# A six-layer transformer block: packed expert weights loaded earlier, one adder changed for the last expert, the second accumulator read earlier, another order of the first loads

### Which function is being tuned?

```python
x = x + L0_xattn(layernorm(x), ctx_1024)            # 16 heads of 64
x = x + L0_attn(layernorm(x))                       # rotary positions
x = x + L0_ffn(layernorm(x))                        # weights quantised to -1, 0, 1
x = x + L1_xattn(ctx, ctx, layernorm(x), mask)      # 16x16 projection for each head
x = x + L1_attn(layernorm(x))                       # alibi
x = x + L1_ffn(layernorm(x))                        # the experts:

idx = top_k(sigmoid(X @ gate_w.T) + bias, 4)        # w: the chosen scores, normalised
xe = zeros((32, 256, 256)).at[eid, pos].add(X rows)
h = silu(xe @ W1) * (xe @ W3)
out = sum over the 4 experts of a token of w * (h @ W2)
out = out + silu(X @ sw1.T) * (X @ sw3.T) @ sw2.T
```

### What does the change do?

The first loads: the weights of L0_ffn are loaded behind the context of the first tile, into other buffers, and VectorE sums and quantises them in pieces between the score stages of tile 0. The 24 small loads of `diag` become one array that the host builds. For tile 0 alone the scores take turns in two PSUM banks. TensorE does 64 small multiplications before its first stage, and some of the `warm` multiplications in the run-out become more.

The experts: the host packs W1, W3 and W2 of an expert into rows of 1536 bytes. All 32 are loaded in the run-out of the tiles, each into a place of its own, and the loop over the experts loads only the rows, now two consecutive rows of `expert_in` to a partition. The last expert adds into `out` and so waits for expert 30; `out_odd` is read as soon as expert 29 is added, and `out` after expert 31; each of the eight pieces has buffers of its own.

```diff
-        diag = setup.cut(3, P)
-        diag_loads = [(diag[HD * h:HD * h + HD, n, HD * h:HD * h + HD], a["L1_xattn_W" + k])
-                      for n, k in enumerate("qkv") for h in range(P // HD)]
+        diag = const_for_setup([3, P], a["L1_xattn_Wqkv"])
...
             load_x(Tile(0))
-            for dst, src in raw_loads:
-                sp.dma_start(dst, src).then_inc(s_raw, 16)
             for dst, src in first:
                 sp.dma_start(dst, src).then_inc(s_first, 16)
             load_context(Tile(0))
+            for dst, src in raw_loads:
+                sp.dma_start(dst, src).then_inc(s_raw, 16)
             for dst, src in once:
                 sp.dma_start(dst, src).then_inc(s_once, 16)
-            sp.wait_ge(s_setup_pool, 2)
-            for dst, src in diag_loads:
-                sp.dma_start(dst, src).then_inc(s_diag, 16)
...
+        def adder(e):
+            return 0 if e.c == E - 1 else e.c % ADDERS
...
             def load_weights(e):
-                p = e.par
-                if e.back(2).exists:
-                    sp.wait_ge(ex_weights.sem, ex_weights.at(e.back(2), 0))
-                sp.dma_start(ex_w13[:, p, :, 0:EI], a["L1_ffn_W1"][bass.ts(e.c, D), :].rearrange("(c p) n -> p c n", p=P)
-                             ).then_inc(ex_w_in[p], 16)
-                sp.dma_start(ex_w13[:, p, :, EI:], a["L1_ffn_W3"][bass.ts(e.c, D), :].rearrange("(c p) n -> p c n", p=P)
-                             ).then_inc(ex_w_in[p], 16)
-                sp.dma_start(ex_w2[:, p], a["L1_ffn_W2"][bass.ts(e.c, EI), :]).then_inc(ex_w_in[p], 16)
+                sp.dma_start(ex_w[e.c], a["expert_weights"][bass.ts(e.c, P), :]).then_inc(ex_w_in[e.c >= EARLY], 16)
...
                 if t.c == TILES + 1:
                     sp.wait_ge(tail.sem, tail.at(Tile(TILES - 1), "x1"))
-                    load_weights(Tile(0))
-                    load_weights(Tile(1))
+                    for n in range(EARLY):
+                        load_weights(Tile(n))
+                if t.c == TILES + 2:
+                    sp.wait_ge(ffn.sem, ffn.at(Tile(TILES - 1), "added"))
+                    for n in range(EARLY, E):
+                        load_weights(Tile(n))
...
-                sp.dma_start(ex_x[n], expert_in[bass.ts(e.c, CAP), :].rearrange("(k p) d -> p k d", p=P)
+                sp.dma_start(ex_x[n], expert_in[bass.ts(e.c, CAP), :].rearrange("(p k) d -> p k d", p=P)
...
-            for n in range(ADDERS):
-                sp.wait_ge(ex_added[n], 16 * KC * (E // ADDERS))
...
+            sp.wait_ge(ex_added[1], added(Tile(E - 3)))
             for n in range(TILES // 4):
-                load_sum(n)
+                sp.dma_start(sum_odd[n], out_odd[bass.ts(n, 4 * P), :].rearrange("(p r) d -> p (r d)", p=P)
+                             ).then_inc(sum_odd_in, 16)
+            sp.wait_ge(ex_added[0], added(Tile(E - 1)))
+            for n in range(TILES // 4):
+                sp.dma_start(sum_out[n], a["out"][bass.ts(n, 4 * P), :].rearrange("(p r) d -> p (r d)", p=P)
+                             ).then_inc(sum_out_in[n], 16)
...
             def late():
                 pe.wait_ge(s_once, 16 * len(once))
-                pe.wait_ge(s_diag, 16 * len(diag_loads))
+                pe.wait_ge(s_setup_dve, 5)
...
-                if e.back(ADDERS).exists:
-                    pool.wait_ge(ex_added[e.c % ADDERS], added(e.back(ADDERS)))
+                same = e.back(1 if e.c == E - 1 else ADDERS)
+                if same.exists:
+                    pool.wait_ge(ex_added[adder(e)], added(same))
...
             def a_s(t, u):
                 dve.wait_ge(scores_ps.sem, scores_ps.at(t, u))
...
+                if t.c == 0 and u < 2:
+                    sum_weights(u)
+                if t.c == 0 and u == 3:
+                    weight_scales()
+                if t.c == 0 and u >= 4:
+                    quantise_weights(u - 4)
...
-    2:c_wo 2:m_xt 2:m_gu 0:f_xt 0:f_up 0:warm.16 2:m_out
+    2:c_wo 2:m_xt 2:m_gu 0:f_xt 0:f_up 0:warm.22 2:m_out
...
-    0:c_wo 0:warm.9 0:m_xt 0:m_gu 0:warm.13 0:m_out 0:warm.45
+    0:c_wo 0:warm.9 0:m_xt 0:m_gu 0:warm.22 0:m_out 0:warm.45
```

More of the change, by code:

```diff
@@ L160 @@
     0:a_tr.6 1:f_up 2:d_av.2 0:a_z.6 2:d_s.3 3:m_xt 0:a_tr.7 0:a_v.0 0:a_z.7 3:m_gu 0:a_v.1 0:a_y 2:d_tr.6
-    2:d_tr.7 2:d_av.3 1:f_ht 2:d_r 1:f_down 3:m_out 2:d_o 0:warm.7 0:b_xt 0:b_qkv 0:warm.9 1:d_xt 2:c_xt 1:d_g
+    2:d_tr.7 2:d_av.3 1:f_ht 2:d_r 1:f_down 3:m_out 2:d_o 0:warm.7 0:b_xt 0:b_qkv 0:warm.16 1:d_xt 2:c_xt 1:d_g
     2:c_qkv 1:d_s.0 0:b_qkt 0:warm.5 0:b_s 1:d_tr.0 2:c_s 1:d_tr.1 1:d_av.0 0:b_tr 1:d_s.1 0:b_av 1:d_tr.2
     0:b_aot 0:b_wo 1:d_tr.3 0:warm.4 2:c_tr 1:d_av.1 1:d_s.2 2:c_av 1:d_tr.4 2:c_aot 1:d_tr.5 2:c_wo 1:d_av.2
-    1:d_s.3 2:m_xt 2:m_gu 0:f_xt 0:f_up 0:warm.16 2:m_out 1:d_tr.6 1:d_tr.7 1:d_av.3 1:d_r 0:warm.4 1:d_o
+    1:d_s.3 2:m_xt 2:m_gu 0:f_xt 0:f_up 0:warm.22 2:m_out 1:d_tr.6 1:d_tr.7 1:d_av.3 1:d_r 0:warm.4 1:d_o
     0:warm.7 0:f_ht 0:warm.3 1:c_xt 0:f_down 1:c_qkv 0:warm.3 0:d_xt 0:d_g 1:c_s 0:d_s.0 0:d_s.1 0:warm.4
     0:d_tr.0 0:d_tr.1 0:warm.4 1:c_tr 0:d_av.0 1:c_av 0:d_s.2 0:d_tr.2 1:c_aot 0:d_tr.3 1:c_wo 0:d_av.1 0:d_s.3
-    0:d_tr.4 1:m_xt 1:m_gu 0:d_tr.5 0:d_av.2 0:warm.4 0:d_tr.6 0:warm.12 1:m_out 0:d_tr.7 0:d_av.3 0:d_r
-    0:warm.4 0:d_o 0:warm.10 0:c_xt 0:c_qkv 0:warm.8 0:c_s 0:warm.16 0:c_tr 0:warm.2 0:c_av 0:warm.4 0:c_aot
-    0:c_wo 0:warm.9 0:m_xt 0:m_gu 0:warm.13 0:m_out 0:warm.45
+    0:d_tr.4 1:m_xt 1:m_gu 0:d_tr.5 0:d_av.2 0:warm.4 0:d_tr.6 0:warm.16 1:m_out 0:d_tr.7 0:d_av.3 0:d_r
+    0:warm.4 0:d_o 0:warm.13 0:c_xt 0:c_qkv 0:warm.8 0:c_s 0:warm.19 0:c_tr 0:warm.2 0:c_av 0:warm.4 0:c_aot
+    0:c_wo 0:warm.9 0:m_xt 0:m_gu 0:warm.22 0:m_out 0:warm.45
 """)
@@ L358, in build @@
         down_w = sb("down_w", [P, FF // P, D], BF16)
-        wsum = sb("wsum", [P, 2])
+        wsum = sb("wsum", [P, 2, 2])
         wmean = sb("wmean", [P, 2])
@@ L377, in build @@
         smA = sb("smA", [P, 2, 3, 2])
[L379 to L382, removed]
         xb = sb("xb", [P, 2, D])
@@ L442, in build @@
         part = sb("part", [P, 2, D])
-        s_once, s_diag, s_zero = sem("s_once"), sem("s_diag"), sem("s_zero")
+        up_raw = [prD[:].rearrange("p u k n -> p (u k n)"), prTD[:].rearrange("p u s k n -> p (u s k n)")]
+        down_raw = [prB[:].rearrange("p g c n -> p (g c n)"), prTC[:].rearrange("p g c n -> p (g c n)")]
+        for half in range(2):
+            raw_loads.append((up_raw[half], a["L0_ffn_w1T"][half * P:(half + 1) * P, :]))
+            raw_loads.append((down_raw[half].rearrange("p (c n) -> p c n", n=D),
+                              chunked(a["L0_ffn_w2T"][half * (FF // 2):(half + 1) * (FF // 2), :])))
+        s_once, s_zero = sem("s_once"), sem("s_zero")
         s_first, s_raw = sem("s_first"), sem("s_raw")
@@ L457, in build, with places @@
         ex_xT, ex_h = late.cut(2, DC, CAP), late.cut(2, 2, CAP)
-        late = Area(cx[:].rearrange("p u k d -> p (u k d)"))
-        ex_w13, ex_w2 = late.cut(2, DC, 2 * EI, dt=BF16), late.cut(2, D, dt=BF16)
+        raw_rest = late
+        PACKED = (DC * 2 * EI + D) // 2
+        flat2 = lambda t: t[:].rearrange("p a b -> p (a b)")
+        free_early = [(raw[:, raw_rest.at:], raw.shape[1] - raw_rest.at), (cx[:].rearrange("p u k d -> p (u k d)"), 4 * KC * D),
+                      (flat2(wo), PAIRS * D)]
+        free_late = [(flat2(wqkv_b), DC * 3 * D), (sq[:], FF), (hid[:], FF), (hq[:].bitcast(F32), FF // 2),
+                     (prB[:].rearrange("p g c n -> p (g c n)"), FF), (down_w[:].rearrange("p c n -> p (c n)").bitcast(F32), FF),
+                     (flat2(wo_b), DC * D), (norm2[:], FF), (qkB[:], 2 * D)]
+        def places(buffers):
+            return [b[:, n * PACKED:(n + 1) * PACKED].bitcast(BF16) for b, size in buffers for n in range(size // PACKED)]
+        EARLY = len(places(free_early))
+        ex_w = (places(free_early) + places(free_late))[:E]
+        assert len(ex_w) == E
         late_rows = [Area(w[:].rearrange("p c n -> p (c n)")) for w in (wq, wkT)]
@@ L472, in masked_set @@
             return [psD[:, 0], psD[:, 1]], prD, prTD
[L474 to L478, removed]
+        halves = lambda buffer: [buffer[:, 0:4 * D], buffer[:, 4 * D:8 * D]]
+        sum_odd = (halves(raw[:, raw_rest.at:]) + halves(cx[:].rearrange("p u k d -> p (u k d)")) + halves(flat2(wo))
+                   + [sq[:], hid[:]])
+        sum_out = (halves(flat2(wv)) + halves(flat2(wq)) + halves(flat2(wkT))
+                   + halves(cxT[:].rearrange("p u c b k -> p (u c b k)")))
+        sum_odd_in, sum_stored = sem("sum_odd_in"), sem("sum_stored")
+        sum_out_in = [sem(f"sum_out_in{n}") for n in range(TILES // 4)]
         sum_done = sem("sum_done")
@@ L488, in build, with scores_bank @@
         scores_ps = Signal(sem("scores_ps"), UNITS)
+        def scores_bank(t, u):
+            return psB[:, 0, :] if t.c == 0 and u % 2 else psS[:]
         neg_max = Signal(sem("neg_max"), UNITS)
```

(96 more changed lines are left out.)

26 lines of the change are left out of this document (10 added, 16 removed).

### What does the profiler show before the change?

One profiled execution on the slowest core, in us unless ns is written; L12 is line 12 of the kernel. 1 busy time (PEld: TensorE's weight loads), 2 busy tenths in 40 slices (PEclk: granted clock), 3 DMA queues, 4 the chain that ended last, 5 costly groups with the idle time before them and its releaser, 6 DMA issues.

```text
span 2993.7 us, 60215 instructions
## 1 busy us (share of the span) xinstructions
PE 2842.6 (95%) x23625; PEld 2303.9 (77%) x23625; DVE 1974.0 (66%) x5687; ACT 1819.6 (61%) x4740; POOL 564.8 (19%) x620
## 2 busy tenths in 40 slices
PE   6899999999999999999999999999999999987872
PEld 4778888888888888888888888888888888864562
DVE  3346667676666766767666676676766667666584
ACT  3466666666676666666667666666666666654241
POOL 0001111111111111111111111111111111112373
PEclk9999999999999999999999999999999999999996
DMA  7301211111001111111100111111110011000398
GB/s 247 98 20 66 71 44 44 41 39 35 26 19 40 39 38 38 38 38 38 33 20 22 37 37 37 37 37 37 37 33 16 26 36 37 21 21 26 85 179 225
DMA packets 150059, 153.99 MB, mean 51 GB/s; under 512 B 34169, under 2 KB 143927, under 8 KB 148976
## 3 DMA queue, kind: packets, MB, share of 16 engines
q1 hardware_dynamic: 133264, 133.37, 14.2%
q0 software_dynamic: 15360, 12.57, 2.7%
q10 hardware_dynamic: 1152, 4.19, 0.3%
HBM read 129.14 MB, written 49.91 MB: 60 GB/s over the span
## 4 chain that ended last, share of the span: by engine, by line
PE 87%; DMA 4%; DVE 3%; SPq 2%; issue 2%; POOL 2%; ACT 1%; POOLq 0%; DVEq 0%
PE psS L679 25%; PE psW L679 19%; PE psC L679 12%; PE psB L679 9%; PE psD L679 9%; PE psW L762 4%; PE psD L943 4%; DMA out_odd<-wv,wkT 1%; PE psC L823 1%; PE psB L823 1%; PE psB L696 1%; SPq L578 1%; PE psC L696 1%; DMA cxT<-out_odd 1%; DMA out_x<-wv,wq 1%
## 5 line engine op out<-in xcount | busy, mean ns | idle before, releaser
L679 PE MATMUL psS<-cxT,qk 128*128 128x256 f32 x2048 | 493.0, 384 | 1.8 <-ACT prA L1092 1.8
L679 PE MATMUL psW<-prTA,cx 128*128 128x256 f32 x2048 | 491.7, 383 | 0.7 <-ACT prTA L1064 0.7
L679 PEld LDWEIGHTS psW<-prTA,cx 128*128 128x128 f32 x2048 | 377.6, 190 | 62.9 <-issue 16.6
L679 PEld LDWEIGHTS psS<-cxT,qk 128*128 128x128 f32 x2048 | 370.5, 191 | 48.0 <-ACT prA L1092 2.2
L1445 DVE TENSOR_REDUCE smA<-psS 128x2 f32<-128x512 f32 x256 | 177.1, 692 | 319.9 <-PE psS L679 317.0
L1292 POOL TENSOR_TENSOR stB<-stB,neg_half 128x1 f32<-128x1 f32 x128 | 70.8, 553 | 1596.3 <-DVE stB L1415 1296.4
L1092 ACT ACTIVATE prA<-psS,smA 128x256 f32<-128x256 f32 x512 | 238.0, 470 | 194.2 <-DVE smA L1445 184.7
L1195 ACT ACTIVATE prD<-prD,smD 128x256 f32<-128x256 f32 x504 | 249.6, 498 | 26.2 <-DVE smD L1633 26.2
L1099 ACT ACTIVATE prA<-prA,smA 128x256 f32<-128x256 f32 x512 | 231.0, 502 | 11.0 <-DVE smA L1450 8.1
L1633 DVE CUSTOM_DVE_ANT_0 prD<-psD,mask_add 128x256 f32<-128x256 f32 x504 | 185.3, 420 | 62.2 <-issue 62.2
L1064 ACT ACTIVATE prTA<-psW 128x512 f32<-128x512 f32 x258 | 153.3, 594 | 96.5 <-PE psW L762 88.8
(11 more groups left out here) (287 smaller groups left out, 6021.5 us busy)
## 6 DMA issues: line engine op xcount, KB each, us to landing
cx<-in_ctx SPq DMA_DIRECT2D x32, 512.0 KB
cxT<-in_ctxT SPq DMA_DIRECT2D x64, 256.0 KB
cxD<-in_ctx SPq DMA_DIRECT2D x32, 512.0 KB, 4.0
cxTD<-in_ctxT SPq DMA_DIRECT2D x64, 256.0 KB, 4.5
expert_in<-in_c_empty_rows SPq DMA_DIRECT2D x32, 289.0 KB, 8.2
mask<-in_mask SPq DMA_DIRECT2D x64, 128.0 KB, 2.7
cx<-in_L_ffn_W SPq DMA_DIRECT2D x96, 64.0 KB, 3.5
wq<-expert_in SPq DMA_DIRECT2D x17, 289.0 KB, 3.9
```

The lines of the kernel that those rows point to most:

```text
L679: return pe.matmul(out, lhsT, rhs, start=first, stop=last, **kw)
```

### How fast was the old version?

| what | value |
|---|---|
| median time | 2991.1 us |
| the profiled execution's own time | 2995.41 us |
| its span in the trace | 2993.7 us |
| TensorE / VectorE / ScalarE / GpSimd busy | 95% / 66% / 61% / 19% of the span |
| TensorE busy, 20 to 40 us / 40 to 60 us | 13.49 / 14.68 of 20 us |
| DMA engines busy, 20 to 40 us / 40 to 60 us | 0.90 (290 GB/s) / 0.41 (122 GB/s) |
| 2880 to 2920 us (experts): VectorE, GpSimd, TensorE busy | 34.02, 29.70, 32.20 of 40 us |
| the same stretch: DMA engines busy | 0.97 (178 GB/s) |
| 2960 to 2994 us: DMA engines busy | 0.87 (325 GB/s) |

### What happened to the run time?

New time over old: 0.9924, so faster.

The changed kernel takes 2969.06 us (median of 4 runs, 2966.28 to 2973.2); the kernel before took 2991.52 us in the same comparison. The ratio is 0.9924, with a 95% interval of 0.991 to 0.9938: 0.76% faster, 22.5 us. The two profiled executions have spans of 2993.7 and 2971.1 us, 22.6 us apart.

The account below looks back on a forecast made before the run. Three stretches, each with its own limit (first loads, VectorE's waits for weights in the experts, the last sum), were to gain about 10.5, 8 and 5.5 us, 24 us in sum: 2967 us, range 2957 to 2979.

Parts of the forecast that it names:

- The beginning, 10.5 us: Up to the weight products: one diag load, other constants landing at about 42 us, tile 0 starting earlier; gain about 10.5 us.
- Quantising fits into VectorE's waits: In the beginning, quantising in pieces of some 2 us was to fit into VectorE's waits.
- The loop, 8 us: Experts: without 7.2 us of weight waits in 80 us, VectorE is the floor, about 3.95 us each; gain about 8 us.
- Adds land sooner once the weights are out of the loop: Experts: an add takes 5.48 us to land with DMA engines at 0.97, against 3.64 us where less is under way.
- The end, 11.7 us for 4 MB fewer behind the last add, less 6 us for the serial last expert, 5.5 us: Last sum: out_odd read beforehand leaves 8 of 12 MB, 11.7 us less; the waiting last expert costs about 6 us.
- The longer warm runs cost nothing: The extra warm multiplications stand where TensorE waits and should cost nothing.
- The rival, 2999 us: Warm runs and VectorE pieces delay tile chains, adds keep 5.5 us, serial last expert on top: 2999 us; slower, chance 0.03.

### Why was the prediction nearly right?

Main cause, from the traces and runs: the kernel is 22.5 us faster because three stretches became shorter, the beginning by 9.5 us (its span to tile 2's queries fell from 164.0 to 154.5 us), the loop over the experts by 8.2 us (130.0 to 121.8 us) and the end by 6.2 us (52.4 to 46.2 us). In the beginning the products of weights start 6.1 us sooner, with one load in place of 24 and tile 0's weights first, and TensorE then keeps its full clock, 3.4 us. In the loop GpSimd's adds wait less for one another: their landing made up 60% of the chain of waits before and 25% after the change. At the end most of the gain, 5.3 us, came already with one buffer for each piece of the sum. The 2.6 ms between tile 2's queries and the experts differ by 1.3 us, less than the spread of 3.3 us among the kernels with the same code there.

The forecast was 2967 us, by 10.5, 8 and 5.5 us for the three; measured 2969.06 us. The three sizes came out near, but none of them by the forecast's own steps alone.

- *The beginning, 10.5 us, because the last constants for the products land at about 42 us and the products start then instead of at 52.6 us:* right that the small loads were the wait and that tile 0 had to start sooner too, wrong in the sum. The products began at 46.46 us and waited for no load: tile 0's own work had become the later chain, so this was worth 6.1 us (7.6 to 8.0 us in four other traces with this beginning). The remaining 3.4 us are TensorE's clock, at half speed twice behind the products before the change (0.57 of full speed at 52.6 to 56.6 us, 0.51 at 107.5 to 111.0 us) and at 1.00 throughout after it; the forecast had no term for it. That 9.5 us (9.5 to 11.4 us in the five traces) lies near 10.5 us is partly luck. With the 24 small loads put back alone TensorE waited 10.4 us for the last of them and the beginning took 165.1 us: nothing of the gain was left. With the order of the large loads put back alone the products began at 52.62 us and it took 160.7 us.
- *Quantising fits into VectorE's waits:* only in part. The quantising pieces (47 to 65 us) left the units of tile 0 at 4.9 us each, but the sums of the weights stand in the chain with 2.25 us twice, between the first scores.
- *The loop, 8 us, because VectorE no longer waits for weights and becomes the floor at 3.95 us for each expert:* the gain was right, the path was not. VectorE stands nowhere in the chain of waits from 2840 to 2920 us before the change, which runs over GpSimd's adds and their landing. With the packed weights still loaded in the loop VectorE waited for no weights in that stretch, and only 4.7 of the 8.2 us came. Where nothing disturbs the changed kernel, an expert takes 3.70 us (reciprocals at 2817.88, 2821.57 and 2825.27 us), which is GpSimd's pace, two issues of 1.54 us and two gaps of 0.30 us; VectorE takes 3.44 us in the first experts, before GpSimd's adds follow one another (2807.25, 2810.69 and 2814.13 us). The forecast named GpSimd's 3.7 us, but as the limit behind VectorE. That its 0.25 us for each expert came out is luck: it went from 4.21 to 3.95 us, the whole loop from 4.05 to 3.83 us (125.5 and 118.8 us for 31 intervals), both ends lower by nearly the same.
- *Adds land sooner once the weights are out of the loop:* right, and borne out by the chain of waits. 4.5 to 5.5 us before, 4.3 to 5.0 us with the packed weights in the loop, 3.8 to 4.1 us after. Loading the rows in twice as many pieces cost nothing.
- *The end, 11.7 us for 4 MB fewer behind the last add, less 6 us for the serial last expert, 5.5 us:* this step failed, though 6.2 us came out. The sum itself has a slip: 8 of 12 MB at the same rate are 26.1 us and not 27.5 us, 13.1 us less. Measured, the sum became 15.2 us shorter, and the last two adds cost 9.0 us more. What the forecast missed is that each of the eight pieces now has its own buffers. With the old adders and both accumulators read behind the last add, but with these buffers, the sum took 34.3 us instead of 39.3 us and the end 47.1 us against 52.4 us before: 5.3 us of the gain. Reading out_odd early then takes 10.2 us off the sum and changing the adder with it puts 9.3 us on the last adds (9.04 us to land instead of 3.64 us for the add that the last expert waits for), worth 0.4 to 2.2 us together. Delaying the reading by one expert moved the slow add to the last expert (3.66 and 8.53 us) and left the end at 45.0 us: what is read early is paid for by the adds beside it.
- *The longer warm runs cost nothing:* not contradicted, not isolated.
- *The rival, 2999 us, with adds that keep their 5.5 us and a serial last expert on top:* its second half was seen in part, 9.0 us, but smaller than what the sum gave back.

Open: whether the early reading brings anything at all beyond the spread; how much of the 5.3 us is the buffers and how much the order in which the pieces are read; and what the 64 small multiplications before the first stage, the two PSUM banks for tile 0's scores and the longer warm runs did, which no run takes out. Why the clock fell behind a wait of 2.6 us before the change and not after it is open too.

### What carries over to other kernels?

Ahead of a long pipeline, look for all chains that meet at the first common wait: when two have nearly one length, shortening either alone brings little, and an experiment that undoes one shows nearly the whole gain as its own. Look at TensorE's granted clock behind a wait as well: here a third of the gain of the beginning was clock and not waiting. An engine's idle time is not yet the limit of a loop: VectorE's waits for weights could go without the whole gain coming, as the chain ran over GpSimd's adds. Many tiny loads cost their issues one after another (0.46 us each here), even with idle DMA engines; let the host build the array. Where the DMA engines are full, reading early what is read anyway moves time rather than saves it; a store that frees the buffer of the next load is a wait worth removing first.

### What did the runs show of the hardware?

- Small packets cost engine time: with the weights' rows of 256 and 512 bytes packed to 1536 bytes and still loaded in the loop, the packets of 80 us fell from 23,716 to 11,581, the queue of plain loads moved 9.85 MB in 43.2% of the engines' time instead of 9.36 MB in 46.8%, and the loop became 4.7 us shorter, with one load in place of three. Between 1156 and 2312 bytes no difference was seen (5.92 MB in 29.8% and 6.10 MB in 30.8%). The Trainium skill, "DMA: Bandwidth & Descriptors", section "Specifications", puts the smallest transfer at line rate at 512 bytes; the traces agree in direction, on both sides of it.
- GpSimd's indirect adds take about twice the engine time of plain loads: 5.34 MB in 53.6% of 80 us, beside 6.10 MB in 30.8%. They are half of the DMA traffic of the loop by time even with the weights gone.
- TensorE's clock was at its lower level (0.57 and 0.51 over stretches of 4.0 and 3.5 us) behind waits of 3.0 and 2.6 us in the kernel before, and 3.4 us were lost by it between the products and tile 2's queries: 111.4 us in the two kernels that have it, 108.1 us in the six that don't.
- An indirect add beside 4 MB of plain reads took 9.04 and 8.53 us to land, beside little else 3.64 to 3.83 us.
- VectorE's cast of 256 elements took 0.28 us in the first experts and 0.55 to 0.59 us once GpSimd's adds were running behind one another, and the reciprocals' distance went from 3.44 to 3.70 us. No run isolated why.
